# Top-2 experts on tokens sorted into expert lists in DRAM, in place of all eight experts on every token

## The diff under test

After the side work of a group, a matmul with a triangular matrix ranks each token within each expert's list, and GpSimd writes every token's row twice, by indirect DMA, to its two places in a DRAM list (`x_rows`, cleared during attention). A table of 39 tiles of 128 rows is made on VectorE. Each tile then loads its rows and its expert's first weights (644 columns of fp32 with biases), goes through one transpose, four hidden and four output matmuls in plain fp32, and is written to the token's home row by an indirect DMA. At the end both results of every token are loaded and added with their gates. The side work of the four groups now runs one group after another, interleaved, ahead of all tiles. The norms' Newton steps become one `pow` on GpSimd. In attention the masked copies are now of K, not of Q, so that the scores of one strip of four heads are one matmul of 512 columns. The cut diff:

```diff
+CAP = B * S
+NT = (2 * B * S + E3 * 127) // 128
...
+NW = 4
...
+    x_rows = nc.dram_tensor("x_rows", [XROWS, XW], F32).ap()
+    y_home = nc.dram_tensor("y_home", [TRASH + 2 * B * S, D], F32).ap()
...
+        sp.wait_ge(zeros_ready, 1)
+        x_all = x_rows.rearrange("(p r) c -> p (r c)", p=128)
+        for i in range(NZ):
+            n = XROWS // 128 * XW // NZ
+            sp.dma_start(x_all[:, n * i:n * i + n], zeros).then_inc(zeroed, 16)
...
+        def load_tile(t):
+            i = t % NW
+            if t >= NW:
+                sp.wait_ge(t_y, t - NW + 1)
+            e = sp.value_load(expert_i[:, t:t + 1], min_val=0, max_val=E3 - 1)
+            r = sp.value_load(row_i[:, t:t + 1], min_val=0, max_val=E3 * CAP)
+            sp.dma_start(xt[i], x_rows[bass.ds(r, 128), :]).then_inc(xt_loaded[i], 16)
+            sp.dma_start(packs[i], dram["exp_pack"][e]).then_inc(pack_loaded[i], 16)
+
+        sp.wait_ge(table_ready, 1)
+        for n in range(NG):
+            sp.wait_ge(scattered[n], 16 * 2 * GB)
+        for t in range(NT):
+            load_tile(t)
...
+        for i in range(NW):
+            sp.wait_ge(y_sent[i], 16 * ((NT - i + NW - 1) // NW))
+        for g in range(NG):
+            for k in range(2):
+                sp.dma_start(y_back[g][:, k, :, :], y_rows_dram[k, :, g * GB:(g + 1) * GB, :]).then_inc(y_loaded[g], 16)
...
-            for s in range(HQ):
-                for i in (2 * half, 2 * half + 1):
-                    strip = slice(32 * i, 32 * i + 32)
-                    ins = mm(bank4(SCORE_BANK[i])[:, s, :], q_masked[strip, s, tokens], k_cols[strip, tokens],
-                             tile_position=(32 * i, 0))
+            for i in (2 * half, 2 * half + 1):
+                strip = slice(32 * i, 32 * i + 32)
+                ins = mm(bank4(SCORE_BANK[i]), q_cols[strip, tokens], k_masked[strip, :, tokens],
+                         tile_position=(32 * i, 0))
...
-        def hidden(m, e, chunks):
-            if e == 0 and chunks[0] == 0:
-                pe.wait_ge(e_hcols, m + 1)
-            for c in chunks:
-                after_start(pe, m_hid, FC * (m * E3 + e) + c - 1)
-                w = slice(e * FF + c * 128, e * FF + (c + 1) * 128)
-                low, high = w1e_low[:, w], w1e_high[:, w]
-                tokens = bass.ts(m, GT)
-                mm(ps[:, c % 2, :], low, hcols[:, tokens], stop=False)
-                mm(ps[:, c % 2, :], high, hcols_low[:, tokens], start=False, stop=False)
-                mm(ps[:, c % 2, :], high, hcols[:, tokens], start=False).then_inc(m_w1, 1)
...
+        def ranks(n):
...
+            ones_all = one_col.to_broadcast([128, 128])
+            pe.matmul(small(32, 32), tri, chosen[:, :, :].rearrange("p b e -> p (b e)"), start=True, stop=False,
+                      skip_group_check=True)
+            for j in range(GB - 1):
+                pe.matmul(small(32 + (j + 1) * E3, (GB - 1 - j) * E3).rearrange("p (b e) -> p b e", e=E3), ones_all,
+                          chosen[:, j:j + 1, :].to_broadcast([128, GB - 1 - j, E3]), start=False, stop=(j == GB - 2),
+                          skip_group_check=True)
+            for j in range(GB):
+                ins = mm(small(64, E3), ones_all, chosen[:, j, :], start=(j == 0), stop=(j == GB - 1))
...
+        def turn_tile(t):
+            pe.wait_ge(xt_loaded[t % NW], 16 * (t // NW + 1))
+            pe.transpose(bank4(3 + t % 2)[:, 0, :], xt[t % NW][:, 0:D], ident[:, :]).then_inc(t_turned, 1)
+
+        def tile_hidden(t):
+            pe.wait_ge(t_xT, t + 1)
+            pe.wait_ge(pack_loaded[t % NW], 16 * (t // NW + 1))
+            for c in range(FC):
+                ins = mm(bank4(t % 2)[:, c, :], packs[t % NW][:, c * 128:(c + 1) * 128], xtT[t % 2])
+            ins.then_inc(t_hidden, 1)
+
+        def tile_out(t):
+            e = pe.value_load(expert_i[:, t:t + 1], min_val=0, max_val=E3 - 1)
+            pe.wait_ge(t_relu, t + 1)
+            after_start(pe, t_y, t - 1)
+            for c in range(FC):
+                ins = mm(bank4((2, 5)[t % 2])[:, 0, :], hid[t % 2][:, c, :],
+                         w2e[:, bass.ds(e, 1), c, :].rearrange("p a d -> p (a d)"), start=(c == 0), stop=(c == FC - 1))
+            ins.then_inc(t_out, 1)
...
+        for t in range(NT):
+            if t + 2 < NT:
+                turn_tile(t + 2)
+            if t + 1 < NT:
+                tile_hidden(t + 1)
+            tile_out(t)
 
...
+        def rows_turned(n):
+
+            act.wait_ge(e_back, n + 1)
+            if n >= 2:
+                act.wait_ge(scattered[n - 2], 16 * 2 * GB)
+            act.activation(hrow[n % 2][:, :, :, D], homes.rearrange("p (k b) -> p k b", k=2)[:, :, n * GB:(n + 1) * GB],
+                           ACT.Copy)
+            for k in range(2):
+                ins = act.activation(hrow[n % 2][:, k, :, 0:D], bank4(3), ACT.Copy)
+            ins.then_inc(e_row, 1)
...
+        def tile_turned(t):
+            act.wait_ge(t_turned, t + 1)
+            act.activation(xtT[t % 2], bank4(3 + t % 2)[:, 0, :], ACT.Copy).then_inc(t_xT, 1)
+
+        def tile_relu(t):
+            act.wait_ge(t_hidden, t + 1)
+            if t >= 2:
+                act.wait_ge(t_out, t - 1)
+            for c in range(FC):
+                ins = act.activation(hid[t % 2][:, c, :], bank4(t % 2)[:, c, :], ACT.Relu,
+                                     bias=packs[t % NW][:, FF + c:FF + c + 1])
+            ins.then_inc(t_relu, 1)
...
+        def spread(which, n, src, eps):
+
+            c = GB * (NORMS.index((which, n)) % 4)
+            for j in range(GB):
+                nch.did(v.bn_stats(st[:, c + j, :], src(j)))
+            nch.join()
+            for j in range(GB):
+                nch.did(v.bn_aggr(mv[:, c + j, :], st[:, c + j, :]))
+            nch.join()
+            v.tensor_scalar(rs[:, 0, c:c + GB], mv[:, c:c + GB, 1], eps, None, ALU.add).then_inc(var_ready, 1)
...
+        def find_places(n):
+
+            v.wait_ge(e_rank, n + 1)
+            nch.step(v.tensor_tensor(rank[:, :, :], small(32, 32).rearrange("p (b e) -> p b e", b=GB),
+                                     first_slot[:, :].unsqueeze(1).to_broadcast([S, GB, E3]), ALU.add))
+            nch.did(v.tensor_tensor(first_slot[:, :], small(64, E3), first_slot[:, :], ALU.add))
+            nch.step(v.tensor_tensor(picked[:, :, :, :], oh2[:, :, :, :],
+                                     rank[:, :, :].unsqueeze(2).to_broadcast([S, GB, 2, E3]), ALU.mult))
+            nch.step(v.tensor_reduce(place[:, :, :], picked[:, :, :, :], AX, ALU.add))
+            v.tensor_copy(place_i[:, n, :, :], place[:, :, :]).then_inc(e_place, 1)
+
+        def list_tiles():
...
+        def tile_target(t):
+            v.wait_ge(xt_loaded[t % NW], 16 * (t // NW + 1))
+            v.tensor_tensor(target[:, t:t + 1], xt[t % NW][:, D:D + 1], slots[:, t:t + 1], ALU.max).then_inc(t_target, 1)
+
+        def tile_out(t):
+            v.wait_ge(t_out, t + 1)
+            if t >= NW:
+                v.wait_ge(y_sent[t % NW], 16 * (t // NW))
+            v.tensor_tensor(y_out[t % NW], bank4((2, 5)[t % 2])[:, 0, :], packs[t % NW][:, FF + FC:PACK], ALU.add).then_inc(t_y, 1)
+
+        for t in range(NT):
+            tile_target(t)
+            tile_out(t)
...
+        def combine(g):
+            v.wait_ge(y_loaded[g], 32)
+            for j in range(GB):
+                nch.did(v.scalar_tensor_tensor(out=row(x4, g, j), in0=y_back[g][:, 0, j, :],
+                                               scalar=gates[:, 0, g * GB + j:g * GB + j + 1], in1=row(x4, g, j),
+                                               op0=ALU.mult, op1=ALU.add))
...
+        def power(which, n):
+
+            k = NORMS.index((which, n))
+            c = GB * (k % 4)
+            pool.wait_ge(var_ready, k + 1)
+            pool.tensor_tensor(rs[:, 3, c:c + GB], rs[:, 0, c:c + GB], minus_half[:, :], ALU.pow).then_inc(power_ready, 1)
...
+        def scatter(n, sequences):
+
+            pool.wait_ge(zeroed, 16 * NZ)
+            pool.wait_ge(e_place, n + 1)
+            pool.wait_ge(e_row, n + 1)
+            for j in sequences:
+                for k in range(2):
+                    pool.indirect_dma_start(x_rows, bass.IndirectOffsetOnAxis(ap=place_i[:, n, j, k:k + 1], axis=0),
+                                            hrow[n % 2][:, k, j, :], None).then_inc(scattered[n], 16)
...
+        scatter(2, range(GB))
+        scatter(3, range(GB))
+
+        for t in range(NT):
+            pool.wait_ge(t_target, t + 1)
+            pool.wait_ge(t_y, t + 1)
+            pool.indirect_dma_start(y_home, bass.IndirectOffsetOnAxis(ap=target[:, t:t + 1], axis=0),
+                                    y_out[t % NW], None).then_inc(y_sent[t % NW], 16)
```

More of the change, by code:

```diff
@@ L30 @@
 C_VECTORS = 14
+CAP = B * S
+NT = (2 * B * S + E3 * 127) // 128
+NTP = 40
+XW = D + 1
+XROWS = E3 * CAP + 256
+TRASH = NTP * 128
+NZ = 13
+NW = 4
+PACK = FF + FC + D
+N_ROUTE = 128 + 64 + NTP + 2 * B + 1
```

(350 more changed lines are left out.)

463 lines of the change are left out of this document (170 added, 293 removed).

## The computation

```python
B, S, D = 16, 128, 128                          # 2048 tokens
x = _L0_cond_ref(...)                            # adapter per sequence, layer norm
x = _L1_cond_ref(...)                            # attention, 16 heads of 8 columns, then a feed-forward of 512
x = _L2_cond_ref(...)                            # feed-forward chosen by sequence, layer norm
# _L3_cond_ref
h_flat = h.reshape(-1, D)                        # after two norms and a gamma and beta per sequence
probs = jax.nn.softmax(h_flat @ router_w, axis=-1)
gates, idx = jax.lax.top_k(probs, TOPK)          # TOPK = 2 of E = 8
gates = gates / gates.sum(-1, keepdims=True)
combine = jnp.zeros((N, E), h_flat.dtype).at[jnp.arange(N)[:, None], idx].add(gates)
hid = jax.nn.relu(jnp.einsum('nd,edf->nef', h_flat, exp_w1) + exp_b1)   # FF = 512
eout = jnp.einsum('nef,efd->ned', hid, exp_w2) + exp_b2
y = jnp.einsum('ned,ne->nd', eout, combine)
return x + y.reshape(x.shape)
```

## Baseline

| | us |
|---|---|
| median of 3 runs (lowest to highest) | 537.46 (534.89 to 540.31) |
| the profiled execution: its own time | 538.56 |
| the profiled execution: span in the trace | 536.8 |
| PE busy in the span | 471.9 (88%) |
| DVE, ACT, POOL busy | 304.6, 226.2, 110.6 |
| mean granted clock of TensorE | 0.919 |
| share of the chain that ended last: PE, DVE, ACT | 74%, 18%, 3% |

### Profiler output for the unedited kernel

How to read it: one execution, slowest core, us unless ns; L and a number is a source line. 1 busy time by engine, 2 the same in 40 slices (tenths; PEclk the granted TensorE clock), 3 DMA queues, 4 the chain that set the end, 5 groups by cost and what they waited for, 6 DMA issues and landing times.

```text
span 536.8 us, 10883 instructions
## 1 busy us (share of the span) xinstructions
PE 471.9 (88%) x3828; PEld 393.9 (73%) x3828; DVE 304.6 (57%) x1521; ACT 226.2 (42%) x423; POOL 110.6 (21%) x83
## 2 busy tenths in 40 slices
PE   2993467999999999887379999999999999999997
PEld 1681245677777777555368999789998899988996
DVE  2489993667877876569852195411756115672112
ACT  1503233244444444566244344636344544434442
POOL 3013343365675661054000000100000000000000
PEclk9956767599999999889769999999999999999999
DMA  7920000043244633304100240001410000000000
GB/s 232 422 85 0 1 1 1 2 158 141 103 153 159 234 161 109 109 1 158 59 0 1 91 114 15 20 1 34 132 53 20 0 0 0 0 21 1 1 1 20
DMA packets 13392, 37.77 MB, mean 70 GB/s; under 512 B 1169, under 2 KB 7569, under 8 KB 11170
## 3 DMA queue, kind: packets, MB, share of 16 engines
q1 hardware_dynamic: 13346, 37.18, 19.8%
HBM read 36.12 MB, written 1.05 MB: 69 GB/s over the span
## 4 chain that ended last, share of the span: by engine, by line
PE 74%; DVE 18%; ACT 3%; issue 3%; DMA 1%; SPq 0%; DVEq 0%; ACTq 0%
PE ps L330 64%; PE ps L467 6%; DVE xn L961 3%; DVE st L953 2%; ACT p_area L806 2%; DVE rs L946 1%; DVE q_masked L1054 1%; DMA p_area<-in_adapters 1%; DVE rs L948 1%; DVE rs L947 1%; PE ps L494 1%; DVE mv L956 1%; PE ps L499 1%; DVE biasx L1085 1%; DVE y_rows L961 1%
## 5 line engine op out<-in xcount | busy, mean ns | idle before, releaser
L872 ACT ACTIVATE ff_area<-ps,weights 128x512 f32<-128x512 f32 x128 | 86.6, 688 | 109.4 <-PE ps L330 108.6
L330 PEld LDWEIGHTS ps<-w_area,ff_area 128*128 128x128 f32 x1024 | 122.4, 192 | 5.6 <-issue 1.9
L330 PE MATMUL ps<-w_area,ff_area 128*128 128x128 f32 x1024 | 123.3, 275 | 0.0
L1247 DVE SCALAR_TENSOR_TENSOR xn<-ps,comb,xn 128x128 f32<-128x128 f32 (+1 forms) x128 | 36.0, 344 | 91.9 <-PE ps L330 90.1
L806 ACT ACTIVATE p_area<-ps 128x512 f32<-128x512 f32 x64 | 38.2, 597 | 66.9 <-PE ps L330 66.9
L330 PE MATMUL ps<-hcols,w1e_low 128*128 128x512 f32 (+1 forms) x128 | 56.5, 441 | 4.3 <-ACT ff_area L872 3.0
L1328 POOL TENSOR_TENSOR biasx<-biasx,mneg 128x2048 f32<-128x2048 f32 x12 | 49.1, 4095 | 10.5 <-ACT mneg L756 10.2
L330 PE MATMUL ps<-hcols,w1e_high 128*128 128x512 f32 (+1 forms) x128 | 51.0, 398 | 0.0
L330 PE MATMUL ps<-hcols_low,w1e_high 128*128 128x512 f32 (+1 forms) x128 | 50.6, 396 | 0.0
L1085 DVE CUSTOM_DVE_ANT_0 biasx<-ps,biasx 128x128 f32<-128x128 f32 x192 | 42.2, 285 | 7.4 <-PE ps L330 7.3
L330 PE MATMUL ps<-k_cols,q_masked 32*128 32x128 f32 x512 | 39.3, 297 | 2.8 <-DVE mx L1085 1.5
(11 more groups left out here) (185 smaller groups left out, 713.9 us busy)
## 6 DMA issues: line engine op xcount, KB each, us to landing
biasx<-in_attn_bias SPq DMA_DIRECT2D x12, 1024.0 KB, 4.9
biasx<-in_l_w SPq DMA_DIRECT2D x16, 512.0 KB, 4.2
bias<-in_attn_bias SPq DMA_DIRECT2D x4, 1024.0 KB, 11.5
biasx<-in_l_rows SPq DMA_DIRECT2D x16, 192.0 KB, 3.3
w1e<-in_exp_w SPq DMA_DIRECT2D x1, 2048.0 KB, 11.6
w_area<-in_exp_w SPq DMA_DIRECT2D x1, 2048.0 KB, 16.0
x_in<-in_x SPq DMA_DIRECT2D x4, 256.0 KB, 7.1
out<-xn SPq DMA_DIRECT2D x4, 256.0 KB, 2.3
```

The source lines that it names most:

```text
L330: return pe.matmul(o, l, r, start=start, stop=stop, **kw)
L872: act.activation(ffT[e % 2][:, c, :], ps[:, c % 2, :], ACT.Relu, bias=b1e[:, e * FC + c:e * FC + c + 1]).then_inc(m_hid, 1)
L1247: v.scalar_tensor_tensor(out=row, in0=bank4(2 + e % 2)[:, j, :], scalar=comb[:, bass.ds(b, 1), e], in1=row, op0=ALU.mult, op1=ALU.add).the ...
```

## A guess before measuring

TensorE was taken to bound the expert stage, 275 to 537 us, which the change removes. Attention to 213, side work to 318, writes and loads to 339, tiles to 456 and tail 12 gave 468 us, range 425 to 520.

## Measured

The kernel now needs 1.2% more time.

The changed kernel takes 544.21 us (median of 4 runs, 542.80 to 545.81) against 537.87 us for the kernel before (4 runs, 534.89 to 540.31): ratio 1.0121, 95% interval 1.0063 to 1.0180. It is about 1% slower. The profiled execution took 544.03 us, with a span of 542.2 us. Some executions of a kernel run slower than the rest; all ratios here leave them out and the medians do not, which matters to the changed kernels only where the relu alone was put first (536.25 us, and 534.94 without them).

A forecast was written before the change was run, and what follows sets the result against it.

The forecast's parts named there:

- Attention ends near 218 us, 213 with longer score matmuls: End of attention: near 218 us by the profile; longer score matmuls may save 5 us, so 213.
- 45 us for group 0 and 20 us of VectorE for each further group, 105 in all: Side work between attention and tiles: 45 us for group 0, about 20 per further group, 105 in all, to 318.
- 21 us for the last group's eight writes and the first tile's loads: Between side work and tiles: last group's indirect writes and first loads, guessed at 21 us, so tiles start at 339.
- 2.9 us per tile, 3 with the clock: Tile loop: a load of about 3.3 us in every two tiles; 39 tiles at 3 us take 117, to 456.
- 12 us for the tail: After the tiles: landing the last write, reading back, adding and storing take about 12 us, to 468.
- GpSimd's indirect writes may set the pace: Tile loop, strongest way to be slower: at 5.5 us per write, 39 tiles take 215 us, total about 566.
- the break-even: Tile loop: the pace, about 4.8 us per tile, at which the change would neither gain nor lose time.

## Looking back

### Why the prediction was wrong

The forecast was 468 us, faster by 13%; measured were 544 us, 1% slower. The matmul work it counted on was saved, but the path gave the time back in waiting: TensorE's busy time fell by 96.5 us, from 471.9 to 375.4, and its idle time grew by 102 us, from 65 to 167. **Main cause:** each tile needs the routing of all tokens, so the four groups' side work, three quarters of which ran beside the expert matmuls before, now stands alone ahead of the tiles, at 150 us (226 to 376) in place of 46; and the 39 tiles take 3.29 us each, where 2.31 was reached once two waits were taken out of the loop. TensorE idles 33 us longer in the side work, 26 us longer in the tiles than in the old expert stage, and 40 us in the new scatter, first loads and read-back.

- **"Attention ends near 218 us, 213 with longer score matmuls": wrong by 13 us.** The row taken as attention's end was a turn of the last sequence's scores, with its sums, norm and residual still to come; the last residual of attention starts at 228.9 us in the trace before and at 226.0 after. The stage did get 3 us shorter, but that the longer matmuls did it is not shown: they themselves kept TensorE busy only 1.5 us less, and the norms changed too.
- **"45 us for group 0 and 20 us of VectorE for each further group, 105 in all": the largest miss, 150 us.** The step that failed was to cost a further group by the busy time of one engine, as if the groups were free to overlap. VectorE was busy only 62 of the 150 us, and TensorE, which the term left out, 99. In program order each group's layer 2 stood on TensorE behind earlier groups' norms, router and ranks: TensorE waited 40.6 us there for VectorE (up to 370 us). The same pieces listed with layer 2 of the next group first, with the other engines' lists and the guards made to fit, brought the kernel to 517.14 us, 27.1 less, and that wait to 14.9 us. Moving only the token norm on VectorE gave 10.3 us, since much of the wait went on to the ranks. What is left, 123 us with 94 us of TensorE busy in it, is still 18 above the forecast. The exposed matmuls are not new work: they took TensorE's time beside the experts too; what is new is that nothing fills the waits between them.
- **"21 us for the last group's eight writes and the first tile's loads": 5 too many, 15.7 measured.** It was called a guess, and no row had a price for a write. From the last group's places at 376.0 us the eight writes and their landing take until 388.4, and SP's table reads and the first rows until 391.7.
- **"2.9 us per tile, 3 with the clock": mis-sized; 3.29 measured.** TensorE's own work, forecast at 2.2 us, was near the 2.1 that it was busy per tile once the waits were gone (a turn is one record of 0.33 us in the trace, not two of 0.12). The wait for rows was seen rightly, though TensorE waited 0.37 us per tile for them and not the 0.7 that the forecast left: eight buffers in place of four took it away and 19.3 us with it (524.89 us). Not seen was a second wait: ScalarE copies tile t+2 ahead of the relu of tile t, so each output waits for a turn, a copy and a relu in turn, 21.1 us in all. With the relu first and four buffers the kernel took 536.25 us; with both, 504.42 us and 2.31 us per tile. Whether TensorE sets that pace or SP, whose table reads and issues take 2.17 us per tile, stays open. The clock was no part: it was 0.98 in the tile stage.
- **"12 us for the tail": 20.5 measured**, from the last output at 521.7 us to the end at 542.2 us: 0.88 us on GpSimd for the last write but one, 2.22 us until the last has landed, 1.5 us of issue, 4.8 us until the second group's results are back, 6.8 us of adds on VectorE from there on, the last store.
- **"GpSimd's indirect writes may set the pace": they did not.** One keeps GpSimd 0.96 us, far from the 4.8 us of the break-even. The last group's eight do stand on the path between the router and the tiles: they start 0.77 us after its places are known, follow one another at mostly 1.26 us, and the last lands at 388.4 us.

The misses add up: 13 + 45 - 5 + 13 (130 us from the first turn to the last output, not 117) + 8 = 74 us, the distance from 468 to the span of 542. With layer 2 listed first, the relu ahead of the copy and eight buffers together the kernel takes 477.98 us, a ratio of 0.8924 to the kernel before: the saving existed, and it was the order of the work and the late loads that lost it. That this comes near the forecast of 468 does not bear the forecast out, since it is another kernel.

### What to carry to other kernels

When a change makes a later stage wait for a whole earlier one (a sort, a routing table), first list what ran hidden under the later stage: here TensorE was relieved of 96.5 us of work and idled 102 us more. An estimate of exposed, interleaved work must be a walk through each engine's program in order, not the busiest engine's total; and a loop over small tiles has as many limits as it has hand-overs, so removing one (8.0 or 19.3 us) can leave the next in place, while removing both gave 39.8. The engine that issues the loads is one of these hand-overs, and its reads and issues per tile belong in the sum.

### What the runs showed of the hardware

An indirect write of 128 rows of 516 bytes kept GpSimd 0.96 us, with 0.30 us between two of them, and landed in 2.3 us; the writes of 128 results of 512 bytes landed in 2.6 us:

```profile
y_home<-k_late,target POOLq DMA_INDIRECT x39, 2.6
...
x_rows<-v_late,place_i POOLq DMA_INDIRECT x16, 2.3
```

The Trainium skill, "DMA: Bandwidth & Descriptors", section "Anatomy of one DMA — SWDGE (gpsimd) path", fits a transfer issued from GpSimd as 2.0 us plus its bytes over 436,000 per us; for 66,048 bytes that is an estimate of 2.15 us, and the trace's 2.3 us agrees to 0.15 us. For the results, at nearly the same estimate, the trace's 2.6 us is 0.45 us above it.

Score matmuls with four times the columns and a quarter of the number left TensorE as busy as before: 37.8 us for 128 records of 512 columns against 39.3 us for 512 of 128. The inverse square roots as a power on GpSimd took 1.03 us for 128x4 elements. One table entry read by SP from on-chip memory took 0.26 to 0.31 us, and two such reads with two issues 2.17 us per tile.
